# A feed-forward block with a new order of work, its residuals added by TensorE and its statistics read from PSUM

### What is the reference?

```python
def fp4_quant_dequant(x):
    xb = x.reshape(shape[:-1] + (shape[-1] // BLOCK, BLOCK))
    scale = jnp.max(jnp.abs(xb), axis=-1, keepdims=True) / 6.0
    scale = jnp.maximum(scale, jnp.float32(1e-12))
    xn = xb / scale
    idx = jnp.searchsorted(_MID, jnp.abs(xn))
    q = _GRID[idx] * jnp.sign(xn) * scale
    return q.reshape(shape)
...
gate = fp4_linear(x, w_gate)
y = fp4_linear(x, w_up)
h = jax.nn.silu(gate) * y
return fp4_linear(h, w_down)
...
x = _layernorm(x + _L1_xattn_ref(ctx_1024, x), axis=-1)
x = _layernorm(x + _L1_ffn_ref(x, L1_ffn_w_gate, L1_ffn_w_up, L1_ffn_w_down), axis=-1)
```

### Which lines change?

TensorE adds the residual into banks E and Y by one more matmul with the identity; statistics and scaling then read the bank, and the bank is reused only after the scaling. The product of gate and up moves from GpSimd to VectorE, which reads the up half straight from PSUM; ScalarE no longer copies that half, and makes one step of the rounding with a Relu. The steps of the engines are put in another order, with the expansion and x one tile further ahead.

```diff
+MAGIC4 = 1.5 * 2.0 ** 22
...
-    def stats(self, dve, n, u):
+    def stats(self, dve, n, u, r=None):
         dve.wait_ge(self.added, n + 1)
-        dve.bn_stats(self.st[:, u, :], self.r[:, u, :]).then_inc(self.summed, 1)
+        dve.bn_stats(self.st[:, u, :], self.r[:, u, :] if r is None else r).then_inc(self.summed, 1)
...
                 def expand(m):
                     if later(m, 1):
-                        pe.wait_ge(first.added, m)
+                        pe.wait_ge(first.fin, m)
...
-                        mm = pe.matmul(ps[:, E, 0:D], env.path[:, b, t * P:(t + 1) * P], env.ctx3[:, b, k, :], start=k == 0, stop=k == 2)
-                    mm.then_inc(expanded, 1)
+                        pe.matmul(ps[:, E, 0:D], env.path[:, b, t * P:(t + 1) * P], env.ctx3[:, b, k, :], start=k == 0, stop=False)
+                    pe.matmul(ps[:, E, 0:D], env.ident[:], env.X[:, place(m), :], start=False, stop=True).then_inc(first.added, 1)
...
                     pe.wait_ge(h_kept, 2 * m + 2)
                     if later(m, 1):
-                        pe.wait_ge(final.added, m)
+                        pe.wait_ge(final.fin, m)
                     for c in range(M1):
...
                     mm.then_inc(y_done, 1)
...
+                    pe.matmul(ps[:, Y, 0:D], env.ident[:], env.X[:, place(m), :], start=False, stop=True).then_inc(final.added, 1)
+
+                def step(n):
                     if exists(n + 1):
-                        turn_x(n + 1, 1 - u)
+                        gate_up(n + 1)
                     if exists(n - 2):
-                        turn_h(n - 2, u, 0)
-                    if exists(n + 3):
-                        expand(n + 3, 1 - u)
+                        turn_h(n - 2)
+                    if exists(n + 4):
+                        expand(n + 4)
+                    if exists(n + 2):
+                        turn_x(n + 2)
                     if exists(n - 2):
-                        turn_h(n - 2, u, 1)
-                        down(n - 2, u)
+                        down(n - 2)
...
             @block.scalar
...
+                def rise(r):
+
+                    return act.activation(r, r, ACT.Relu, scale=MAGIC4, bias=lift[:])
+
+                def step(n):
                     if exists(n + 1):
+                        keep_gate(n + 1)
+                    if exists(n + 2):
+                        act.wait_ge(x_exp, n + 3)
+                        rise(xr[:]).then_inc(x_step, 1)
+                    if exists(n - 1):
+                        act.wait_ge(h_exp, n)
+                        rise(hr[:]).then_inc(h_step, 1)
                     if exists(n - 2):
+                        keep_h(n - 2)
+                    if exists(n + 3):
+                        first.finish_scaled(act, n + 3, (n + 3) % 2, env.X[:, place(n + 3), :], ps[:, E, 0:D])
+                    if exists(n + 2):
+                        keep_x(n + 2)
                     if exists(n - 3):
...
+                        final.finish_scaled(act, n - 3, v, final.xo[:, v, :], ps[:, Y, 0:D])
...
             @block.vector
...
+                    if exists(n):
+                        multiply(n)
                     if has_x:
+                        reduce_x(n + 2)
+                    if exists(n):
+                        reduce_h(n)
+                    if has_first:
+                        first.stats(dve, n + 3, v, ps[:, E, 0:D])
+                    if has_final:
+                        final.stats(dve, n - 3, w, ps[:, Y, 0:D])
+                    if has_first:
+                        first.aggregate(dve, n + 3, v)
...
+                        scales(n)
+                    if has_final:
+                        final.aggregate(dve, n - 3, w)
...
             @block.gpsimd
...
-                        pool.tensor_tensor(h[:, u, :].rearrange("p (k n) -> p k n", k=2), gu[:, 0:2, :], gu[:, 2:4, :], ALU.mult).then_inc(h_done, 1)
...
+                    if exists(n + 3):
+                        first.root_and_shift(pool, n + 3, (n + 3) % 2)
                     if exists(n - 3):
-                        final.root_and_shift(pool, n - 3, v)
...
+                        final.root_and_shift(pool, n - 3, (n - 3) % 2)
```

More of the change, by code:

```diff
@@ L2333, in stage_ffn1 @@
         sb = lambda n, s, d=F32: ctx.enter_context(nc.sbuf_tensor("h_" + n, s, d))
-        xs, xi = sb("xs", [P, 2, D // QB]), sb("xi", [P, 2, D // QB])
-        hs, hi = sb("hs", [P, 2, F1 // QB]), sb("hi", [P, 2, F1 // QB])
-        xn, xmagic = sb("xn", [P, D]), sb("xmagic", [P, D])
+        NX, NH = D // QB, F1 // QB
+        most = sb("most", [P, NX + NH])
+        scale = sb("scale", [P, 3, NX + NH])
+        inv = sb("inv", [P, 2, NX + NH])
+        lift = sb("lift", [P, 1])
+        xn, xr = sb("xn", [P, D]), sb("xr", [P, D])
         xq, xqT = sb("xq", [P, 2, D]), sb("xqT", [P, 2, CH, P])
-        gu = sb("gu", [P, 4, HALF])
-        h, hmagic = sb("h", [P, 2, F1]), sb("hmagic", [P, F1])
+        gate = sb("gate", [P, 2, 2, HALF])
+        h, hr = sb("h", [P, 3, F1]), sb("hr", [P, F1])
         hq, hqT = sb("hq", [P, 2, F1]), sb("hqT", [P, 2, M1, P])
@@ L2344, in stage_ffn1 @@
         final = Tail(nc, ctx, sem, env, "v", 2, None, shifts=True)
[L2345 to L2348, removed]
+        names = ("lifted", "x_reduced", "h_reduced", "halved", "scaled", "x_unit", "x_exp", "x_step", "x_sum", "x_round",
+                 "x_quantised", "x_turned", "x_kept", "gu_done", "gate_kept", "h_done", "h_unit", "h_exp", "h_step", "h_sum", "h_round",
+                 "h_quantised", "h_turned", "h_kept", "y_done")
+        (lifted, x_reduced, h_reduced, halved, scaled, x_unit, x_exp, x_step, x_sum, x_round,
+         x_quantised, x_turned, x_kept, gu_done, gate_kept, h_done, h_unit, h_exp, h_step, h_sum, h_round,
+         h_quantised, h_turned, h_kept, y_done) = (sem(n) for n in names)
         out_sent = [sem(f"out_sent{u}") for u in range(2)]
@@ L2352, in stage_ffn1 @@
         split = lambda a: a.rearrange("p (n k) -> p n k", k=QB)
+        tile = lambda n: env.X[:, place(n):place(n) + 1, :]
+        blocks = lambda n: tile(n).rearrange("p o (n k) -> p (o n) k", k=QB)
         def place(n):
@@ L2358, in stage_ffn1, with pipeline @@
         first.place = final.place = place
-        def pipeline(engine, step):
-            for n in range(-3, NT + 3):
-                step(n, n % 2)
+        def pipeline(step):
+            for n in range(-4, NT + 3):
+                step(n)
         def exists(m):
@@ L2375, in _, with gate_up @@
             def _(pe):
-                def gate_up(m, u):
+                def gate_up(m):
+                    u = m % 2
                     pe.wait_ge(x_kept, m + 1)
                     for k in range(2):
+                        if k == 1 and later(m, 1):
+                            pe.wait_ge(h_done, m)
                         for half in range(2):
-                            if later(m, 1):
-                                pe.wait_ge(gu_kept, 4 * m - 3 + 2 * k + half)
+                            if k == 0 and later(m, 1):
+                                pe.wait_ge(gate_kept, 2 * m - 1 + half)
                             for c in range(CH):
@@ L2386, in gate_up, with turn_x @@
                             mm.then_inc(gu_done, 1)
-                def turn_x(m, u):
+                def turn_x(m):
+                    u = m % 2
                     pe.wait_ge(x_quantised, m + 1)
@@ L2397, in turn_x, with turn_h, expand @@
                     mm.then_inc(x_turned, 1)
-                def turn_h(m, u, k):
+                def turn_h(m):
+                    u = m % 2
                     pe.wait_ge(h_quantised, m + 1)
[L2401 to L2413, removed]
-                    mm.then_inc(h_turned, 1)
-                def expand(m, u):
+                    if later(m, 1):
+                        pe.wait_ge(h_kept, 2 * m - 1)
+                    for c in range(4):
+                        mm = pe.transpose(ps[:, TH, c * P:(c + 1) * P], hq[:, u, c * P:(c + 1) * P], env.ident[:])
+                    mm.then_inc(h_turned, 1)
+                    pe.wait_ge(x_kept, min(m + 4, NT))
+                    if m + 3 >= NT:
+                        pe.wait_ge(h_kept, 2 * m)
+                    for c in range(4, M1):
+                        w = P if c < M1 - 1 else LASTF
+                        mm = pe.transpose(ps[0:w, TX, (c - 4) * P:(c - 3) * P], hq[:, u, c * P:c * P + w], env.ident[:])
+                    mm.then_inc(h_turned, 1)
+                def expand(m):
                     if later(m, 1):
-                        pe.wait_ge(first.added, m)
+                        pe.wait_ge(first.fin, m)
                     if m == 0:
@@ L2424, in expand @@
                     for k in range(3):
-                        mm = pe.matmul(ps[:, E, 0:D], env.path[:, b, t * P:(t + 1) * P], env.ctx3[:, b, k, :], start=k == 0, stop=k == 2)
-                    mm.then_inc(expanded, 1)
-                def down(m, u):
```

(207 more changed lines are left out.)

### What did one profiled run look like?

The page is one execution under the profiler, slowest core; times in us unless marked ns, Lnnn a source line. Parts: engine busy times, 40 slices in busy tenths (PEclk is TensorE's granted clock), DMA queues, the critical chain, the costliest instruction groups (busy, mean ns, idle before and its releaser), DMA issues. The chain is left out here.

```text
span 2588.1 us, 30844 instructions
## 1 busy us (share of the span) xinstructions
PE 1913.0 (74%) x8952; PEld 1097.9 (42%) x8952; DVE 1747.9 (68%) x4015; ACT 1061.1 (41%) x2993; POOL 656.2 (25%) x988
## 2 busy tenths in 40 slices
PE   4698989989956899995788597778750102788887
PEld 3243444444333566664333245644410001555554
DVE  1776757768523677776449697668752886988885
ACT  1265656656722555553256340111151522333332
POOL 4222132221100111111014203423320000555554
PEclk8799999999988999998899798989875555899998
DMA  5304133031015000001000000010010001000000
GB/s 136 89 31 93 33 71 78 15 95 41 2 70 157 1 1 0 0 0 37 0 0 0 0 0 1 9 61 6 1 28 21 1 1 31 7 11 13 11 11 17
DMA packets 55192, 76.16 MB, mean 29 GB/s; under 512 B 19600, under 2 KB 44545, under 8 KB 51457
## 3 DMA queue, kind: packets, MB, share of 16 engines
q1 hardware_dynamic: 52761, 74.24, 10.6%
q10 hardware_dynamic: 2304, 0.40, 0.1%
HBM read 48.22 MB, written 26.01 MB: 29 GB/s over the span
## 5 line engine op out<-in xcount | busy, mean ns | idle before, releaser
L513 DVE TENSOR_REDUCE nm<-banks 128x1 f32<-128x512 f32 (+3 forms) x608 | 369.6, 655 | 178.4 <-PE banks L706 153.1
L453 ACT ACTIVATE PT<-banks 128x512 f32<-128x512 f32 (+3 forms) x768 | 345.4, 493 | 237.4 <-PE banks L719 231.9
L1464 PE MATMUL banks<-XT,wguT 128*128 x576 | 256.8, 606 | 59.4 <-ACTq L1608 25.5
L702 PE MATMUL banks<-Ks,Qs 96*128 96x512 bf16 (+3 forms) x768 | 237.4, 340 | 64.9 <-DMA Ks<-parts_d 53.1
L719 PE MATMUL banks<-Qs,Ks 99*128 99x512 bf16 (+3 forms) x768 | 251.5, 334 | 15.0 <-ACT PT L453 10.1
L1464 PEld LDWEIGHTS banks<-XT,wguT 128*128 128x128 f32 x576 | 110.8, 194 | 205.0 <-issue 189.7
L1136 ACT ACTIVATE Pr<-banks,nmx 128x77 f32<-128x77 f32 x512 | 158.7, 329 | 90.2 <-DVE nmx L1010 87.3
L387 POOL TENSOR_SCALAR_AFFINE_SELECT PT<-PT 128x512 f32<-128x512 f32 x128 | 81.2, 635 | 420.8 <-ACT PT L453 420.8
L2384 PE MATMUL banks<-wguT,h_xqT 128*128 128x352 f32 x512 | 166.0, 479 | 0.4 <-ACT h_xqT L2465 0.3
L734 PE MATMUL banks<-PT,V 128*32 128x512 f32 (+3 forms) x1536 | 164.9, 501 | 0.0
L1185 PE MATMUL banks<-G,xnT 128*128 (+2 forms) x384 | 151.3, 518 | 0.9 <-ACT xnT L1145 0.9
(11 more groups left out here) (349 smaller groups left out, 3829.8 us busy)
## 6 DMA issues: line engine op xcount, KB each, us to landing
parts_d<-part SPq DMA_DIRECT2D x96, 128.0 KB
Qs<-parts_d SPq DMA_DIRECT2D x16, 384.0 KB
Ks<-parts_d SPq DMA_DIRECT2D x16, 384.0 KB
vw_d<-vws SPq DMA_DIRECT2D x32, 154.0 KB
VW<-vw_d SPq DMA_DIRECT2D x4, 1152.0 KB
X<-in_x_dram SPq DMA_DIRECT2D x4, 1024.0 KB
Qs<-parts_d SPq DMA_DIRECT2D x16, 256.0 KB
Ks<-parts_d SPq DMA_DIRECT2D x16, 256.0 KB
```

The costliest lines, as they stand in the source:

```text
L453: act.activation(PT[:, K % 3, h, 0:n], scores_at(G, k, h)[:, 0:n], ACT.Exp, scale=HD0 ** -0.5).then_inc(exp_done, 1)
L513: dve.tensor_reduce(out, a, AX.X, ALU.max, negate=True).then_inc(s_maxed, 1)
L702: mm = pe.matmul(o[:, a * stride:a * stride + k1 - k0], Qs[0:ROWS, G % NG, h, t * P:(t + 1) * P], Ks[0:ROWS, G % NG, h, k0:k1], start=True ...
L1464: mm = pe.matmul(ps[:, m, :], env.wguT[:, c, k, m * P:(m + 1) * P], env.XT[:, c, bass.ds(BLK * b, BLK)], start=c == 0, stop=c == CH - 1)
```

### How fast was the old version?

| | |
|---|---|
| measured time, median of 3 | 2587.32 us (2584.78 to 2589.2) |
| profiled execution: its own time / its span | 2589.81 us / 2588.1 us |
| busy over the whole span | PE 1913.0, DVE 1747.9, ACT 1061.1, POOL 656.2 us |
| 2300 to 2400 us, in the middle of the stage | PE 84.51, DVE 83.48, ACT 36.46, POOL 56.18 us, granted PE clock 0.94 |
| 2400 to 2500 us | PE 87.49, DVE 86.30, ACT 36.06, POOL 58.83 us, granted PE clock 0.94 |

### What happened to the run time?

Change in run time: +1.7%.

| | before | after |
|---|---|---|
| median of 4 | 2586.23 us (2584.78 to 2589.2) | 2630.40 us (2625.03 to 2637.94) |
| ratio, 95% interval | | 1.0171 [1.0144, 1.0199] |
| profiled execution: own time / span | 2589.81 / 2588.1 us | 2629.24 / 2627.4 us |
| first gate_up starts at | 2189.25 us | 2190.49 us |
| first to sixth gate_up | 56.75 us | 44.44 us |

The change made the kernel slower by 1.7%. The last four rows, from the starts of gate_up in the two timelines, add up to the 39.3 us between the two spans: +1.2, -12.3, +41.1 and +9.2 us. The medians lie 44.2 us apart.

The account below looks back on a forecast made before the run. It took one serial chain through TensorE and ScalarE as the bound: 12.87 us plus some 0.4 for clock, about 13.3 us a tile against 11.76. Over 32 tiles nearly 50 us more, less a few at the ends: 2632 us, range 2602 to 2656.

Parts of the forecast that it names:

- The serial chain: Each step of the stage runs as one chain through TensorE and ScalarE, from gate_up to down: 12.87 us at full clock.
- The clock's term: TensorE's part of each step takes some 0.4 us longer at the lower granted clock of 0.94.
- The ends: Shorter work at the stage's start and end may give back a few us of the nearly 50 us lost.
- the step before: In this stage of the kernel before, seventeen tiles in 200 us make 11.76 us a tile.
- The freed VectorE time: VectorE's work per tile drops to some 8.5 us, and the time freed stays off the path.
- What TensorE waited for before: Of 11.76 us a tile TensorE works about 9.6; the rest is waiting on VectorE, held up by GpSimd.
- The way to the other side: ScalarE waits fall where TensorE would idle anyway: some 10.9 us a step, about 2560 us; chance of faster 0.12.

### Why was the prediction right?

**The main cause.** The kernel got slower, 2630.4 us against 2586.2, because banks E and Y now stay taken until ScalarE has scaled them, and ScalarE scales only after copying what TensorE has just turned. In the trace of the kernel after TensorE stands still twice in every step, 1.24 us ahead of the expansion and 1.02 us ahead of the down multiplication, with its clock lowered in most steps on top. With nothing changed but the two scalings moved ahead of the copies on ScalarE, the kernel took 2539.1 us, 91 us less.

**The serial chain was the right reading.** The prediction followed the waits of the diff through the two engines' orders and found one chain per step, gate_up, turn, copies, scaling, expansion, turn, copy, scaling, down, instead of the sum of one engine's work. It put the chain at 12.87 us at full clock; the trace of the kernel after shows 12.45 in a step at full clock (2317.60 to 2330.05). It was too long mainly where ScalarE's instructions run into each other: copies and scaling were put at 1.11 + 0.60 us, and 1.37 us passed from the first copy's start to TensorE's release (2404.19 to 2405.56). The scaling took 0.56 us from PSUM, where it had taken 0.60 from SBUF. The two matmuls with the identity were put at 0.50 us each; with them left out the full-clock step was 0.86 us shorter.

**The clock's term was too small.** The prediction added 0.4 us a step for the lower granted clock, carried over from the mean of 0.94 in the kernel before. Its own figures give more: the chain has 10.2 us of TensorE's work, which at 0.94 takes some 0.65 us longer. The steps after took 13.54 us on average, so 1.09 us over the full-clock step: the loss of clock was sized from the state before and not from the new waits. Of eight down multiplications in a row from 2312 to 2412 us two took 3.02 us and six between 4.45 and 4.71 us. This loss belongs to the waits: with the scaling of bank E alone moved ahead of the copies (11.35 us a step, 2576.2 us in all) and with both moved (10.09 us) TensorE was granted full clock from 2300 to 2480 us. That is why the two waits, 2.26 us a step, gave back 3.45 us a step (13.54 less 10.09) when they went, 90 of the 91 us over 26 steps.

**The ends were mis-sized, and there was luck in the sum.** The prediction took 1.5 us a tile for all 32 tiles, 48 us, less a few at the stage's start and end. The steps did become 1.58 us longer (13.54 against 11.96), but so near the forecast because errors cancel: the chain was put 0.42 us too long, the clock's term 0.7 us too small and the step before at 11.76 us instead of 11.96. And they did so over 26 steps only, which makes 41.1 us. The first five steps gave back 12.3 us, and the stretch after the last gate_up cost 9.2 us more, with the down multiplications waiting 1.3 to 3.6 us for a scaling there. That the sum came out at 44 us slower where some 45 were forecast is partly luck; the direction and the mechanism are not.

**The freed VectorE time stayed off the path, as forecast.** VectorE needed about 7.5 us a tile after (109.5 us busy in 200 us, at 13.62 us a tile there), not the 8.5 forecast, and 10.0 before. Part of that is collisions with GpSimd that went. The costliest VectorE group of the kernel before, 2300 to 2500 us (count, busy us, mean ns, idle before):

```profile
L2517 DVE TENSOR_TENSOR h_h<-h_h,h_hmagic 128x704 f32<-128x704 f32 x16 | 22.2, 1385 | 0.0
```

and what took its place after:

```profile
L2562 DVE SCALAR_TENSOR_TENSOR h_h<-h_hr,h_h 128x704 f32<-128x704 f32 x15 | 13.3, 884 | 0.0
```

One collision in the timeline of the kernel before:

```profile
2349.98 1.69 POOL L2610 TENSOR_TENSOR h_h<-h_gu 128x704 f32<-128x704 f32 x1 [2.50 <-ACT h_gu L2459]
...
2350.15 2.27 DVE L2517 TENSOR_TENSOR h_h<-h_h,h_hmagic 128x704 f32<-128x704 f32 x1
```

The same 704 columns took 1385 ns on average before, 0.85 us alone and 2.27 us when a GpSimd multiplication ran beside them, and 884 ns after, where in the step around 2406 us GpSimd multiplies while VectorE reads PSUM or takes the block maxima. The Trainium skill, page "SBUF — State Buffer", section "SBUF: two separate sides", says that VectorE and GpSimd share one pair of ports as an exclusive lock, and that the loser waits for the whole instruction; the 2.27 us beside a 1.69 us multiplication agree with that. One-input work can be held up too: a step of the rounding of x over 256 columns took 1.52 us beside a GpSimd multiplication (from 2332.47 us on) and 0.30 us without one (2344.82).

**What TensorE waited for before was read too simply.** The prediction put all of the 2.2 us a tile in which TensorE did not work before down to waiting on VectorE. From 2300 to 2500 us, with 17 tiles, the trace of the kernel before shows 1.1 us a tile of waiting for the rounded x from VectorE (19.1 us), 0.5 for ScalarE's copy of the turned h (8.9 us), and some 0.6 in slow down multiplications: five of 17 took 4.43 to 5.78 us instead of 3.05. The forecast did not rest on this reading, since its chain was built from the new order.

**The way to the other side was real, but another order had to open it.** The forecast's rival was that the scalings fall where TensorE would idle anyway, 10.9 us a step and 2560 us (TensorE's 9.6 us and two identities of 0.50 make 10.6). In the kernel as changed they do not; with the scalings issued first they do, at 10.09 us a step and 2539.1 us. Two other explanations, the work of the added matmuls and the new order of the steps, do not carry the result. With the matmuls with the identity left out (no residual added) the kernel took 2605.4 us, with both waits in place: 25 us less, but still 17 us over the kernel before on the same chip (2588.1). With the residual added by VectorE and the banks freed by that addition, in the same new order of the steps, it took 2518.2 us, so neither the new order nor the rest of the change is the loss. That is 21 us less than with the scalings in front, but those two kernels differ in more than the matmuls, so the 21 us are not the price of the identity. Nor did a run separate what brought these 70 us under the kernel before: the new order, or the product moved to VectorE.

Banks E and Y hold 256 of 512 columns, so a second buffer in the other half of each bank suggests itself; it was not tried. The Trainium skill, page "PSUM — Partial Sum Buffer", section "PSUM bank collisions raise a hardware error", says that two engines may not use one bank and 32-partition quadrant at the same time even in different columns; no run here shows it. By that rule TensorE still could not expand into one half while ScalarE reads the other.

### What carries over to other kernels?

When a change makes a buffer wait for a later reader, find where that reader stands in its own engine's order, and add up the chain through both orders; the busy shares will not show it. An instruction whose inputs are ready early belongs ahead of those that wait for the engine that it releases: moving two scalings up was worth 91 us. A matmul with the identity is no free addition on an engine that sets the pace: here leaving out 64 of them, of 128x256, gave back 25 us, and VectorE had the time for the additions: with them it was busy 84 of 100 us, and the kernel took 2518.2 us.

### What did the runs show that was not expected?

The two waits did not cost the clock in proportion. With TensorE standing 1.02 us in each step of 11.35 us the clock was 1.00 over every window from 2250 to 2480 us; with 1.24 and 1.02 us in each step it fell to 0.50 in six of eight steps, each time within 0.6 us of the start of the down multiplication, at the end of the second wait or just after it, and each fall cost 1.4 to 1.7 us. So removing the first wait paid 54 us, and the second only 37 more, though they are about as long. No run here varies one wait in small steps, so where between the two patterns the clock begins to fall stays open.
